# A three-layer graph network with residual and layer norm: load order at the start, W2's parts on Pool, warming by constants, and the last residual added in PSUM

## The diff under test

The first loads are issued in another order: x's tile 0 by ScalarE's queue, adjacency blocks 2 and 3 next to each other, the second adjacency ahead of W2. TensorE turns block 3 ahead of tile 1 instead of ahead of tile 2. The high and low parts of W2 are written by Pool instead of VectorE. The warming products read a constant tile of ones instead of zeros that VectorE sets, and are 8 instead of 7. At the end TensorE no longer waits for a signal near the end of the last hidden layer, and tile 3 of the last graph has its residual added by two products with the identity (x's high and low part, written by Pool) in the tile's PSUM bank instead of by VectorE.

```diff
-WARM_UP = 7
+WARM_UP = 8
...
-            for k, loaded in enumerate(x_tile_loaded + x_loaded[:1]):
+            def load_block(k):
                 cols = slice(k * P, (k + 1) * P)
                 sp.dma_start(adj_raw[0][:, :, cols], first_adj[:, :, cols]).then_inc(block_loaded[k], DMA)
-                sp.dma_start(x_rows[0][:, k], x_dram[0, :, k]).then_inc(loaded, DMA)
+
+            def load_x_tile(t):
+                sp.dma_start(x_rows[0][:, t], x_dram[0, :, t]).then_inc((x_tile_loaded + x_loaded[:1])[t], DMA)
+
+            load_block(0)
+            load_block(1)
+            load_x_tile(1)
+            load_block(2)
+            load_block(3)
+            load_x_tile(2)
+            load_x_tile(3)
             load_w(0, W1)
+            sp.dma_start(adj_raw[1][:], adj_dram[1].rearrange("t p m -> p t m")).then_inc(second_loaded, DMA)
             load_w(1, W2)
-            sp.dma_start(adj_raw[1][:], adj_dram[1].rearrange("t p m -> p t m")).then_inc(second_loaded, DMA)
...
+            pool.wait_ge(w_loaded[1], DMA)
+            nc.gpsimd.tensor_copy(w_hi[:, 1], w_raw[:, 1]).then_inc(w2_hi_ready, 1)
+            pool.wait_ge(w2_hi_ready, 1)
+            nc.gpsimd.tensor_tensor(w_lo[:, 1], w_raw[:, 1], w_hi[:, 1].bitcast(F32), ALU.subtract
+                                    ).then_inc(w2_lo_ready, 1)
             lo_of_x(0, 1)
...
+            n, last_x = MT - 1, x_rows[(B - 1) % SLOTS]
+            pool.wait_ge(x_biased, B)
+            pool.wait_ge(ax_done, FT * B)
+            nc.gpsimd.tensor_copy(x_hi[:, n], last_x[:, n]).then_inc(last_x_hi_ready, 1)
+            pool.wait_ge(last_x_hi_ready, 1)
+            nc.gpsimd.tensor_tensor(x_lo[:, n], last_x[:, n], x_hi[:, n].bitcast(F32), ALU.subtract
+                                    ).then_inc(last_x_lo_ready, 1)
...
+            ones = nc.const_aps.tensor(1.0, (P, BANK), mybir.dt.bfloat16)
             def keep_warm(times):
                 for _ in range(times):
-                    nc.tensor.matmul(acc_a[0][:], zeros[:, :P], zeros[:], start=True, stop=True)
+                    nc.tensor.matmul(acc_a[0][:], ones[:, :P], ones, start=True, stop=True)
...
                     if k < MT - 1:
-                        turn_block(k + 1)
+                        if k < MT - 2:
+                            turn_block(k + 1)
+                        if k == 1:
+                            turn_block(k + 2)
                         pe.wait_ge(x_tile_lo_ready, k + 1)
...
             def output_last():
+                pe.wait_ge(ident_r_ready, 1)
+                pe.wait_ge(last_x_lo_ready, 1)
+                for part in (x_hi, x_lo):
+                    nc.tensor.matmul(LAST_PARTS[-1][2][:, :F], ident_r[:], part[:, MT - 1],
+                                     start=part is x_hi, stop=False)
...
-                                              k == 0, k == MT - 1)
+                                              k == 0 and n < MT - 1, k == MT - 1)
...
-            pe.wait_ge(zeros_ready, 1)
             keep_warm(WARM_UP)
...
-            pe.wait_ge(w_lo_ready, 2)
             turn_second(2)
             turn_second(3)
+            pe.wait_ge(w2_lo_ready, 1)
             support2(0, 0)
...
-            hidden2(0, B - 1, h2_near_end)
-            pe.wait_ge(h2_near_end, 1)
+            hidden2(0, B - 1)
             output(0, B - 2, HALF_PARTS[1:])
...
+            act.dma_start(x_rows[0][:, 0], x_dram[0, :, 0]).then_inc(x_tile_loaded[0], DMA)
             for k in range(MT):
                 hi_of_turn(0, 0, k)
...
+                    y_n = y[s][:, n]
                     dve.wait_ge(y_done, 2 * b + i + 1)
-                    nc.vector.tensor_tensor(y[s][:, n], acc[:, :F], x_rows[s][:, n], ALU.add).then_inc(y_added, 1)
-                    dve.wait_ge(y_added, 2 * b + i + 1)
-                    nc.vector.bn_stats(stats[:, n], y[s][:, n]).then_inc(stats_done, 1)
+                    if n < MT - 1:
+                        nc.vector.tensor_tensor(y_n, acc[:, :F], x_rows[s][:, n], ALU.add).then_inc(y_added, 1)
+                        dve.wait_ge(y_added, 2 * b + i + 1)
+                    else:
+                        y_n = acc[:, :F]
+                    nc.vector.bn_stats(stats[:, n], y_n).then_inc(stats_done, 1)
...
-            nc.vector.memset(zeros[:], 0.0).then_inc(zeros_ready, 1)
+            dve.wait_ge(ident_ready, 1)
+            nc.vector.tensor_copy(ident_r[:], ident[:]).then_inc(ident_r_ready, 1)
...
             lo_of_w(0)
-            lo_of_w(1)
             ax(0)
```

More of the change, by code:

```diff
@@ L79, in gcn_resnorm @@
         ident = sb("ident", [P, P])
-        zeros = sb("zeros", [P, BANK], mybir.dt.bfloat16)
         w_raw = sb("w_raw", [P, 3, FT, F])
@@ L113, in gcn_resnorm @@
         rstd = sb("rstd", [P, MT])
+        ident_r = sb("ident_r", [P, P], F32R)
         minus_mean = sb("minus_mean", [P, MT])
@@ L138, in gcn_resnorm @@
         const_set = sem("const_set")
-        ident_ready, zeros_ready = sem("ident_ready"), sem("zeros_ready")
+        ident_ready = sem("ident_ready")
         w_hi_ready, w_lo_ready = sem("w_hi_ready"), sem("w_lo_ready")
+        w2_hi_ready, w2_lo_ready = sem("w2_hi_ready"), sem("w2_lo_ready")
         x_hi_ready, x_lo_ready = sem("x_hi_ready"), sem("x_lo_ready")
@@ L144, in gcn_resnorm @@
         x_biased = sem("x_biased")
+        ident_r_ready, last_x_hi_ready, last_x_lo_ready = [
+            sem(n) for n in ("ident_r_ready", "last_x_hi_ready", "last_x_lo_ready")]
         squares_turned = sem("squares_turned")
-        h1_near_end, h2_near_end = sem("h1_near_end"), sem("h2_near_end")
+        h1_near_end = sem("h1_near_end")
         turn_done = sem("turn_done")
@@ L416, in support3, with hidden2 @@
             def support3(r, u, order):
-                pe.wait_ge(w_lo_ready, 3)
+                pe.wait_ge(w_lo_ready, 2)
                 support(acc_a, h2T_hi, h2T_lo, 2, h2_lo_ready, s3_done, graph(r, u), order)
-            def hidden2(r, u, near_end=None):
+            def hidden2(r, u):
                 s, b = u % SLOTS, graph(r, u)
@@ L427, in hidden2 @@
                         mm = three_passes(acc_b[h][:], s2_hi[:, k, cols], s2_lo[:, k, cols],
-                                          adjT_hi[s][:, k], adjT_lo[s][:, k], k == 0, k == MT - 1,
-                                          near_end if h == FT - 1 and k == MT - 1 else None)
+                                          adjT_hi[s][:, k], adjT_lo[s][:, k], k == 0, k == MT - 1)
                     mm.then_inc(h2_done, 1)
@@ L570, in hi_of_w @@
                 act.wait_ge(w_loaded[n], DMA)
-                if n == 2:
-                    act.wait_ge(w_hi_ready, 2)
                 nc.scalar.activation(w_hi[:, n], w_raw[:, n], ACT.Copy).then_inc(w_hi_ready, 1)
@@ L736, in step @@
                 scale(r, u, HALF_PARTS, mean)
-            nc.vector.memset(zeros[:], 0.0).then_inc(zeros_ready, 1)
+            dve.wait_ge(ident_ready, 1)
+            nc.vector.tensor_copy(ident_r[:], ident[:]).then_inc(ident_r_ready, 1)
             def lo_of_w(n):
[L740 to L743, removed]
+                dve.wait_ge(w_hi_ready, n // 2 + 1)
                 nc.vector.tensor_tensor(w_lo[:, n], w_raw[:, n], w_hi[:, n].bitcast(F32), ALU.subtract
@@ L783, in _ @@
             add_last(LAST_PARTS)
-            scale(0, B - 1, LAST_PARTS[:2] + LAST_PARTS[3:], mean_var[:, :, 0], last_rstd)
+            scale(0, B - 1, LAST_PARTS[:2], mean_var[:, :, 0], last_rstd)
+            i, _, acc = LAST_PARTS[-1]
+            n = MT - 1
+            dve.wait_ge(mean_ready, 2 * (B - 1) + i + 1)
+            dve.wait_ge(rstd_ready, 2 * (B - 1) + i + 1)
+            nc.vector.tensor_scalar(y[(B - 1) % SLOTS][:, n], acc[:, :F], mean_var[:, n, 0:1], last_rstd[:, n:n + 1],
+                                    ALU.subtract, ALU.mult).then_inc(y_normed, 1)
 def kernel(x, adj, L0_gnn_W1, L0_gnn_b1, L0_gnn_W2, L0_gnn_b2, L0_gnn_W3, L0_gnn_b3):
```

## The program it belongs to

```python
def _gcn_layer(x, adj, W, b):
    support = jnp.einsum('bnf,fh->bnh', x, W)
    return jnp.einsum('bnm,bmh->bnh', adj, support) + b
h = jax.nn.relu(_gcn_layer(x, adj, W1, b1))      # x: (16, 512, 256), adj: (16, 512, 512)
h = jax.nn.relu(_gcn_layer(h, adj, W2, b2))      # W1, W2, W3: (256, 256)
out = _gcn_layer(h, adj, W3, b3)
y = x + out
m, v = mean(y, axis=-1), var(y, axis=-1)
result = (y - m) / sqrt(v + 1e-05)
```

## Where the time went without the edit

| what | before |
|---|---|
| time, median of 3 | 412.76 us (412.48 to 414.68) |
| time of the profiled execution | 414.0 us |
| span of the profiled execution | 412.2 us |
| TensorE (PE) busy | 404.0 us, 98% of the span |
| VectorE (DVE) busy | 311.3 us, 76% |
| ScalarE (ACT) busy | 181.5 us, 44% |
| GpSimd (POOL) busy | 102.2 us, 25% |
| chain of waits that ended last | PE 96%, DVE 2%, DMA 1% |

### Profiler output for the unedited kernel

One profiled execution on the slowest core, in us unless ns is written; L12 is line 12 of the kernel. 1 busy time (PEld: TensorE's weight loads), 2 busy tenths in 40 slices (PEclk: granted clock), 3 DMA queues, 4 the chain that ended last, 5 costly groups with the idle time before them and its releaser, 6 DMA issues.

```text
span 412.2 us, 6884 instructions
## 1 busy us (share of the span) xinstructions
PE 404.0 (98%) x2535; PEld 359.4 (87%) x2535; DVE 311.3 (76%) x649; ACT 181.5 (44%) x301; POOL 102.2 (25%) x77
## 2 busy tenths in 40 slices
PE   8999999999999999999999999999999999999994
PEld 5788989898898988989898898989989898898984
DVE  2765887969788796978969788795978869787545
ACT  2646264362624517173362725527163461725343
POOL 2221212323023232212323022232302323124012
PEclk9999999999999999999999999999999999999998
DMA  7994054170623618053270714517053260201003
GB/s 233 206 178 72 2 140 65 53 153 27 144 36 109 96 51 153 1 148 56 67 138 27 161 18 121 84 51 150 29 123 59 95 110 30 72 2 51 2 2 103
DMA packets 137352, 35.24 MB, mean 85 GB/s; under 512 B 117104, under 2 KB 136816, under 8 KB 137328
## 3 DMA queue, kind: packets, MB, share of 16 engines
q1 hardware_dynamic: 137184, 34.74, 38.7%
q10 hardware_dynamic: 144, 0.13, 0.1%
HBM read 26.48 MB, written 8.39 MB: 85 GB/s over the span
## 4 chain that ended last, share of the span: by engine, by line
PE 96%; DVE 2%; DMA 1%; issue 0%; SPq 0%; POOL 0%; DVEq 0%
PE acc_b L320 11%; PE acc_b L324 11%; PE acc_b L321 11%; PE acc_c L320 10%; PE acc_c L321 10%; PE acc_c L324 10%; PE acc_a L320 5%; PE acc_a L355 5%; PE acc_a L354 5%; PE acc_a L358 5%; PE acc_a L324 5%; PE acc_a L321 5%; DMA adj_raw<-in_adj 1%; DVE stats L701 0%; PE turned L344 0%; DVE y L699 0%
## 5 line engine op out<-in xcount | busy, mean ns | idle before, releaser
L263 POOL TENSOR_TENSOR x_lo<-x_rows,x_hi 128x1024 fp32r<-128x1024 f32 x15 | 36.1, 2409 | 156.2 <-DVE x_hi L661 156.2
L320 PE MATMUL acc_c<-s_hi,adjT_hi 128*128 128x256 f32 x248 | 68.7, 277 | 0.3 <-DVE s_lo L634 0.3
L321 PE MATMUL acc_c<-s_lo,adjT_hi 128*128 128x256 f32 x248 | 68.5, 276 | 0.0
L324 PE MATMUL acc_c<-s_hi,adjT_lo 128*128 128x256 f32 x248 | 68.5, 276 | 0.0
L520 ACT ACTIVATE axT_hi<-acc_a 128x512 fp32r<-128x512 f32 x32 | 19.2, 599 | 104.9 <-PE acc_a L324 103.6
L513 ACT ACTIVATE adjT_hi<-turned 128x512 fp32r<-128x512 f32 x62 | 36.8, 600 | 53.9 <-DVE turned L617 49.4
L278 POOL TENSOR_TENSOR rstd<-var_eps,minus_half 128x2 f32<-128x2 f32 x30 | 22.3, 743 | 135.0 <-DVE var_eps L689 135.0
L715 DVE TENSOR_SCALAR y<-y,mean,rstd 128x256 f32<-128x256 f32 x56 | 50.3, 939 | 4.1 <-POOL rstd L278 3.3
L321 PE MATMUL acc_b<-adjT_lo,s_hi 128*128 128x512 f32 x128 | 49.8, 389 | 0.0
L320 PE MATMUL acc_b<-adjT_hi,s_hi 128*128 128x512 f32 x128 | 49.8, 389 | 0.0
L324 PE MATMUL acc_b<-adjT_hi,s_lo 128*128 128x512 f32 x128 | 49.8, 389 | 0.0
(11 more groups left out here) (90 smaller groups left out, 976.8 us busy)
## 6 DMA issues: line engine op xcount, KB each, us to landing
adj_raw<-in_adj SPq DMA_DIRECT2D x60, 256.0 KB, 4.8
out_y<-y SPq DMA_DIRECT2D x31, 256.0 KB, 2.2
x_rows<-in_x SPq DMA_DIRECT2D x15, 512.0 KB, 3.6
adj_raw<-in_adj SPq DMA_DIRECT2D x1, 1024.0 KB, 8.1
w_raw<-in_W SPq DMA_DIRECT2D x3, 256.0 KB, 5.7
x_rows<-in_x SPq DMA_DIRECT2D x4, 128.0 KB, 4.2
b_rows<-in_b SPq DMA_DIRECT2D x1, 512.0 KB, 11.2
out_y<-y ACTq DMA_DIRECT2D x1, 128.0 KB, 2.7
```

Source lines behind the costliest of these rows:

```text
L263: nc.gpsimd.tensor_tensor(x_lo[:], x_rows[s][:], x_hi[:].bitcast(F32), ALU.subtract).then_inc(x_lo_ready, 1)
L320: nc.tensor.matmul(acc, st_hi, mv_hi, start=start, stop=False)
L321: mm = nc.tensor.matmul(acc, st_hi, mv_lo, start=False, stop=False)
L324: return nc.tensor.matmul(acc, st_lo, mv_hi, start=False, stop=stop)
```

## On the chip

Change in run time: -0.43%.

The changed kernel takes 411.06 us (median of 12 executions, 410.86 to 411.67) against 412.71 us for the kernel before (12 executions on the same chip, 412.39 to 414.68): a ratio of 0.9957, 95% interval 0.9946 to 0.9968, so 1.65 us less. The profiled execution of after took 411.03 us, with a span of 409.2 us. The profiled execution of before, at 414.0 us, was 1.3 us above its own median, so the two traces differ by 3.0 us of span, more than the kernels do; the first experiment deals with that.

The account below looks back on a forecast made before the run. TensorE, busy for 98% of the span, was taken to bound the kernel. From 412.76 us, 1.0 us for the start and 0.4 us for the tail came off: about 411.3 us, range 409.6 to 412.8 us.

Parts of the forecast that it names:

- The start's 1.0 us: Start of the kernel: weighed gain of 1.0 us from earlier warming and block 1 brought forward, as usual executions may already clock early.
- a case with an earlier clock: Start: if TensorE's wait for block 1 closes, the higher clock may come one block earlier, giving 1.7 us, capped at 1.9.
- Only holes at the start and the tail count: Whole kernel: TensorE is busy 98% of the span, so only start holes and the tail after its last product can give.
- The clock: Start: TensorE at its lower level until past 9 us; an earlier rise would halve work from 5.99 us, giving 1.7 us.
- The second adjacency, ahead of W2, lands 0.7 us sooner and caps the gain: Start: moved ahead of W2's 256 KB, its load lands at 13.2 us instead of about 13.9, capping the gain at 1.9 us.
- 0.3 to 0.6 us from the smaller holes: Start: the gain expected from closing smaller holes if TensorE's clock does not rise earlier, 0.3 to 0.6 us.
- The tail, 0.4 us: End: VectorE's last addition (0.41 us) goes; two 0.28 us products mostly fit TensorE's 0.26 us wait for s_lo; gain 0.4 us.
- W2's parts on Pool cost nothing: Ahead of support 2: Pool should have W2's parts ready before support 2, so zero effect.
- A stall of TensorE for block 3: Ahead of tile 1: TensorE waits for block 3, losing the warm clock again: 413.8 us; chance of slower 0.05.
- The removed hold: End, at the last hidden layer: the hold shows no idle time, so removing it gives zero.

Follow-up runs that it names:

- the first experiment: The kernel before, with no edit, profiled once more: 412.65 us (10 executions) against 412.51 us (33 more executions of the same kernel on the same chip).

## Review

### Why the prediction was right, and where a step missed

The main cause of the 1.65 us is the start of the kernel: the kernel with the new order of loads and turns and W2's parts on Pool, but the old warming and the old tail, took 411.60 us against 412.51 us, 0.91 us less. The shorter chain behind the last product gives the rest, 0.5 to 0.7 us. The forecast of 1.4 us less, 411.3 us, held, but several steps behind it did not. The start's 1.0 us was weighed between a case with an earlier clock (up to 1.9 us) and one without (0.3 to 0.6 us); neither the warming nor the place of the second adjacency, from which the larger was built, proved to be the cause. That it came near 0.91 us is in part luck.

- **Only holes at the start and the tail count: right.** From the first product of the loop to the last of the kernel TensorE takes 383.34 us before and 383.38 us after, in the first profile of each.
- **The clock: right that usual executions already have it early, wrong in what brings it.** The prediction tied an earlier rise of TensorE's clock to the earlier, longer warming and to the closed hole, but discounted it since the profiled execution lay above the median. A second profile of the unchanged kernel bears the discount out: its first tile ran at the higher level, products 0.23 to 0.31 us apart from 6.68 us on, against 0.42 us and more in the first profile. But the warming shows no part in it: alone it took 412.56 us against 412.51 us, and 4 of its 12 executions went over 413.7 us. Such late executions were 29 of 124 over all kernels that issue x's tile 0 behind block 0 on SyncE's queue, with the old or the new warming (and one more, at 413.29 us, of a kernel whose median is 411.59 us), and 0 of 60 over those that issue it on ScalarE's queue. That the late ones all have a late clock is argued from one trace only.
- **The second adjacency, ahead of W2, lands 0.7 us sooner and caps the gain: the step that failed.** It did land at 12.9 us instead of about 13.5 us in a usual execution, and its landing can be a limit: in a profile of the kernel before with only the new warming TensorE waited 0.39 us for it, until 13.72 us. But its place ahead of W2 is not what gave the gain. Issued behind W2 again, in the otherwise changed kernel, it landed by 12.6 us and the time was 411.16 us; and moved ahead of W2 with nothing else but W2's parts on Pool, in the kernel before, it landed at about 13.1 us (issued at 5.32 us, 7.8 us to land) and the time was not measurably lower (412.25 against 412.61 us, interval 0.9980 to 1.0010). What the runs showed in its place are two causes. First, the DMA engines ran nearly empty between about 3.2 and 4.7 us in before, with block 1 issued behind x's tile 0. Moving that one load to ScalarE's queue, and nothing else, gave 412.13 us against 412.90 us: the trough was gone, and the second adjacency, still behind W2, landed at 12.6 us. Second, block 3 was turned so late that tile 3 waited for its low part: with that order put back in the changed kernel, the time from the last two products of tile 2 to the first of tile 3 grew from 0.46 us, which is their own length, to 0.74 us, and by the medians the kernel gave up 0.3 of its 1.65 us.
- **"0.3 to 0.6 us from the smaller holes": slightly too small.** From the second profile of before to the profile of after, the second adjacency's transposes moved from 13.56 to 12.90 us, 0.66 us; tile 0's earlier start gives 0.32 us of it (6.68 to 6.36 us) and the order of turns 0.34 us. The first part is one pair of traces: with x's tile 0 on SyncE's queue tile 0 started anywhere from 6.15 to 6.75 us in five profiles, and from 6.09 to 6.36 us in the six without.
- **The tail, 0.4 us: right in mechanism, slightly low.** The two products with the identity start 0.12 us apart, so both fit in TensorE's wait of 0.26 us (the prediction's 0.28 us each is the length of a product that overlaps the next). VectorE's addition of 0.41 us is gone; the last scaling, which now reads PSUM, takes 0.54 us instead of 0.41 us, and the chain from the last product's start to the scaling's end went from 3.14 to 2.70 us. By the medians the tail gives 0.5 to 0.7 us, and by the traces about 0.6 us: from the last product's start to the end of the span 5.9 to 6.1 us with the old tail, 5.3 to 5.4 us with the new. The part beyond the chain's 0.44 us, behind the last scaling, was not predicted and stays unexplained. The removed hold shows no idle time on either side and was not run by itself.
- **W2's parts on Pool cost nothing: right.** They end at 15.76 us (14.46 + 1.30), and support 2 starts at 17.68 us.
- **A stall of TensorE for block 3, named as the way to a slower end, did not come.** The turns of blocks 2 and 3 start at 7.82 us with no wait for a load.

Parts undone or done one at a time do not add up exactly: the changes of about 0.3 us are smaller than the intervals of their ratios (some 0.7 us to either side). For the order of turns the traces show it too; for x's tile 0 put back on SyncE's queue in the changed kernel the one trace does not.

### What to carry to other kernels

Look at the DMA rate in fine slices over the first microseconds before counting the bytes of a load: here a stretch at 0 GB/s for 0.3 us, and below half rate for over a microsecond, came with 0.77 us of the median, while 256 KB less in front of a large load made no difference that could be told. Put what the first wait needs at the head of separate queues. And profile a kernel twice before pricing a gap of its start: the first trace here was of a late execution, and half of the difference between the two traces was not the change.

### What had not been expected of the hardware

Block 1 was issued by SyncE at 1.76 us, behind x's tile 0, and landed 4.46 us later, at 6.22 us. With x's tile 0 on ScalarE's queue (the changed kernel with the second adjacency behind W2) the weights for block 1's transposes load from 5.26 us on, after a last wait of 0.18 us for that block: about 1 us sooner, although SyncE had spent only 0.49 us on issuing x's tile 0. (In the other profiles with x's tile 0 ahead of it on SyncE's queue the transposes of block 1 start from 5.74 to 5.99 us, so the gain is 0.5 to 1 us.) The Trainium skill ("DMA: Bandwidth & Descriptors", section "Issuing engines are not separate DMA queues") says that issuing from several engines saves only the issuing sequencer's time, since all transfers share the same 16 engines. The runs agree in direction. By the medians the move was worth more than that time, 0.77 us, but the interval of the ratio (0.9967 to 0.9994) reaches down to 0.25 us; the trough in the DMA rate went with the old place. Why the trough forms behind x's tile 0, and not behind x's tile 1 once the queue is deep, was not settled.

TensorE's clock rose at different places in executions of one kernel: in one profile of the kernel before it was at the higher level by 6.3 us, after a wait of 1.44 us; in the other not until past 9 us, after a wait of 0.79 us. The Trainium skill ("TensorE: Matmul & The Clock Gate", section "What's actually happening") says that the number of slow matmuls at the start of one kernel differs from run to run; these two traces agree. In both the mean granted clock reads 0.996 to 0.997 and the stretches at the start read 1.00, so the slow stretch is to be seen only in the durations of the products.
